# A GRU scan in rounds of eight steps held in PSUM rows, inside a one-core Trainium2 kernel

## The chip, the cores and the metric

The kernel runs on one core of a Trainium2 chip. The core has TensorE (PE, matmuls; PEld is its weight load), VectorE (DVE), ScalarE (ACT), GpSimd (POOL) and SyncE (SP, which only issues DMAs). The metric is the device time of one launch, in microseconds: before the change 546.05 us, the median of 3 runs (545.81 to 546.63).

## The reference

There are 4 sequences of 256 tokens with 256 features, all float32. The first layer's conditioner is a GRU over the tokens, whose hidden state starts from a given vector:

```
gi = x_t @ W_ih + b_ih ;  gh = h @ W_hh + b_hh          # 256 -> 3*256 each, split in r, z, n
r = sigmoid(i_r + h_r) ;  z = sigmoid(i_z + h_z)
n = tanh(i_n + r * h_n)
h = (1 - z) * n + z * h                                  # the output of step t and the state of t+1
```

On the GRU's outputs stands a mixture of 8 experts (top 2, 256 -> 128 -> 256) with a shared expert, whose result is added to x. The second layer is a causal convolution of four taps (the weights are the conditioning vectors), followed by another mixture of 8 small experts (top 2), added again. Only the GRU is sequential: 256 steps, each of which needs the state of the one before.

## The kernel before

The tokens are worked in 8 chunks of 32 steps (STEPS = 32, 4 sequences each, so 128 columns). Every engine has one program written by hand; its order is the order of the calls in `run(c, gru, pre, moe0, moe1)`, with semaphores between engines. In chunk c the GRU steps of c run, and between them stand pieces of other work: the input projections of chunk c+1 (`pre_part`), the first mixture of chunk c-1 (`moe0_part`) and the second layer of chunk c-2 (`moe1_part`). Two more iterations without GRU finish the last chunks. Below, "filler" is all PE work of a step that stands between that step's recurrent matmuls and the next step's.

One GRU step, before the change:

- PE (`gru_step`, L680) waits for the new h and issues, gate by gate (r, hn, z), 2 halves of the contraction x 4 "quads" = 8 matmuls. The stationary operand is h, 128 partitions x 4 columns (the four sequences), read from `hid` with a step of 6 elements. The moving operand is 64 columns of W_hh. Each quad writes 4 PSUM rows at partition 0, 32, 64 or 96, in its own strip of 32 array columns. Each float32 matmul has two weight loads and two MATMUL records in the trace.
- DVE transposes the 128x64 block of `ps_r` in blocks of 32x32 (L471, `turned_r`), which gives the gate as 128 partitions x (2 halves, 4 sequences) in the first 4 of 32 columns; it adds the input projection `gi_r` of the step (L475, `r_arg`); ACT takes the sigmoid (L381, into `cand_mul`). DVE transposes `ps_hn` (L479) into `cand_in`.
- DVE computes i_n + r * h_n for all 8 columns with one scan over 24 elements (L488): three slots for each value (b_hn with multiplier 0, h_n with multiplier 1, i_n with multiplier r). ACT takes tanh (L386).
- ACT takes the sigmoid of -z in rows (L383, `z_rows`), DVE transposes it (L493, `upd_mul`), and a scan of 24 elements (L503) makes the new h. POOL keeps copies (L339, L342).
- PE's `input_z` (L666), at the end of each step's PE work, writes the next step's i_z into `ps_z`: 4 matmuls with 4 columns of the identity as the stationary operand ("a selection": it picks the 4 rows of the step out of `gi_z`, which has time in its partitions). The recurrent z matmuls then accumulate on it. It waits until ACT has read `ps_z`.

Projections of the next chunk are formed in `ps_gi` and `ps_moe1`: `pre_rz` in 10 parts at the steps RZ_AT (L699 the z bias, L703 i_z with time in the rows, L708 i_r with features in the rows), `pre_in` at the steps 27 and 28. At the chunk's end ACT copies i_z (L353), places i_r with its bias (L358, two instructions) and i_n (L367, two). b_hn is written once into `cand_in` (L463).

Of the kernel before, what the change touches and what calls it, by code (L numbers as in the profile page):

```python
# [24 lines left out]
B = 4  # L25
# [14 lines left out]
CARRY = (TAPS - 1) * B  # L40


def build(nc, x_c, small_d, bias_d, w_ih_d, w_hh_d, r0_d, gu_d, dn_d, sg_d, su_d, sd_d, r1_d, d1_d, u1_d, out_c):
    with ExitStack() as ctx:
# [21 lines left out]
        r_bias = sb("r_bias", [P, HALVES])  # L66
# [12 lines left out]
        hid = [sb(f"hid{i}", [P, 3 * HB + 2]) for i in range(2)]  # L79
        turned_r = sb("turned_r", [P, BLOCK])  # L80
        r_arg = sb("r_arg", [P, HALVES, B])
        z_rows = sb("z_rows", [P, BLOCK])
        cand_mul = sb("cand_mul", [P, 3 * HB])
        cand_in = sb("cand_in", [P, (STEPS - 1) * 3 * HB + 3 * BLOCK])
        cand_out = sb("cand_out", [P, 3 * HB])
        upd_mul = sb("upd_mul", [P, 3 * BLOCK])
        gi_z = sb("gi_z", [P, D])
        gi_r = sb("gi_r", [P, HALVES, STEPS, B])
# [59 lines left out]
        r_arg_ready = sem("r_arg_ready")  # L148
# [9 lines left out]
        gi_z_ready = sem("gi_z_ready")  # L158
        gi_r_ready = sem("gi_r_ready")
# [34 lines left out]
        CLEARS, BIASES, POOL_CONSTS = 8, 2 + HALVES, 5  # L194
# [11 lines left out]
        def gate_out(ps, quad):  # L206
            return ps[QF * quad:QF * quad + B, 0:BLOCK].rearrange("p (c f) -> p c f", c=HALVES)
# [10 lines left out]
        def hid_slot(i, which):  # L218

            return slot(hid[i % 2][:, 2:2 + 3 * HB], 3, which)  # L220

        def turned_slot(buf, slots, i):

            return buf.rearrange("p (f c n) -> p c f n", c=HALVES, n=slots)[:, :, :, i]

# [3 lines left out]
        def step_slots(i, half):  # L229

            steps = cand_in[:, 0:STEPS * 3 * HB].rearrange("p (s b c n) -> p s b c n", s=STEPS, b=B, c=HALVES)
            return steps[:, :, :, half, i]
# [7 lines left out]
        def iterations(run):  # L240
            run(0, gru=True, pre=True, moe0=False, moe1=False)
            run(1, gru=True, pre=True, moe0=True, moe1=False)
            for c in range(2, CHUNKS - 1):
                run(c, gru=True, pre=True, moe0=True, moe1=True)
            run(CHUNKS - 1, gru=True, pre=False, moe0=True, moe1=True)
            run(CHUNKS, gru=False, pre=False, moe0=True, moe1=True)
            run(CHUNKS + 1, gru=False, pre=False, moe0=False, moe1=True)

# [98 lines left out]
        def _(act):  # L347
            def copy_gi_z(q):

                act.wait_ge(gi_summed, q + 1)  # L350
                if runs_after(q, 1):
                    act.wait_ge(gi_used, q)
                nc.scalar.activation(gi_z[:, :], ps_gi[:, 0:D], ACT.Copy).then_inc(gi_z_ready, 1)  # L353

            def place_gi_r(q):

                for half in range(HALVES):
                    nc.scalar.activation(  # L358
                        gi_r[:, half, :, :],
                        ps_gi[:, D + half * P:D + (half + 1) * P].rearrange("p (s b) -> p s b", b=B),  # L360
                        ACT.Identity, bias=r_bias[:, half:half + 1]).then_inc(gi_r_ready, 1)

            def place_in(q):

                act.wait_ge(in_summed, q + 1)
                for half in range(HALVES):
                    nc.scalar.activation(step_slots(2, half),  # L367
# [6 lines left out]
            copy_gi_z(0)  # L374
            place_gi_r(0)
            place_in(0)

            def gru_step(c, s):
                n = STEPS * c + s
                act.wait_ge(r_arg_ready, n + 1)  # L380
                nc.scalar.activation(slot(cand_mul[:, :], 3, 2), r_arg[:, :, :], ACT.Sigmoid).then_inc(cand_parts, 1)  # L381
# [4 lines left out]
                nc.scalar.activation(hid_slot(s, 1), slot(cand_out[:, :], 3, 2), ACT.Tanh).then_inc(upd_parts, 1)  # L386

            def run(c, gru, pre, moe0, moe1):
                for s in range(STEPS if gru else TAIL_STEPS):
# [49 lines left out]
                    if pre:  # L439
                        if s == STEPS - 2:  # L440
                            copy_gi_z(c + 1)
                        if s == STEPS - 1:
                            place_gi_r(c + 1)
# [5 lines left out]
        def _(dve):  # L449

            for part in (ps_r[:, 0:BLOCK], ps_hn[:, 0:BLOCK], ps_z[:, 0:BLOCK], cand_mul[:, :],
                         upd_mul[:, 0:3 * HB], hid[0][:, :], hid[1][:, :], x1[:, :, 0:CARRY]):
# [4 lines left out]
            nc.vector.tensor_tensor(r_bias[:, :], b_ir, b_hr, ALU.add).then_inc(biases_ready, 1)  # L457
            dve.wait_ge(cleared, CLEARS)
            nc.vector.memset(slot(cand_mul[:, :], 3, 1), 1.0).then_inc(masks_ready, 1)
            nc.vector.memset(slot(upd_mul[:, 0:3 * HB], 3, 1), -1.0).then_inc(masks_ready, 1)  # L460
            nc.vector.tensor_copy(hid_cols(0), cond).then_inc(h_ready, 1)  # L461
            for half in range(HALVES):
                nc.vector.tensor_copy(step_slots(0, half), b_hn[:, half:half + 1, None].to_broadcast([P, STEPS, B]))\  # L463
                  .then_inc(biases_ready, 1)
            dve.wait_ge(biases_ready, BIASES)
            dve.wait_ge(masks_ready, 2)
            dve.wait_ge(pool_const, POOL_CONSTS)

            def turn_rh(c, n, s):
                dve.wait_ge(r_summed, n + 1)  # L470
                nc.vector.transpose(turned_r[:, :], ps_r[:, 0:BLOCK]).then_inc(r_turned, 1)  # L471
                dve.wait_ge(r_turned, n + 1)
                if s == 0:
                    dve.wait_ge(gi_r_ready, HALVES * (c + 1))
                nc.vector.tensor_tensor(r_arg[:, :, :], halves_of(turned_r[:, :])[:, :, 0:B], gi_r[:, :, s, :],  # L475
                                        ALU.add)\
                  .then_inc(r_arg_ready, 1)
                dve.wait_ge(hn_summed, n + 1)
                nc.vector.transpose(turned_slot(cand_in[:, 3 * HB * s:3 * HB * s + 3 * BLOCK], 3, 1),  # L479
                                    halves_of(ps_hn[:, 0:BLOCK])).then_inc(cand_parts, 1)  # L480

            def candidate(c, n, s):
# [5 lines left out]
                nc.vector.tensor_tensor_scan(cand_out[:, :], cand_mul[:, :], cand_in[:, 3 * HB * s:3 * HB * (s + 1)],  # L488
# [6 lines left out]
            def update(n, s):  # L495
# [4 lines left out]
                if runs_after(n, 2):  # L500
                    dve.wait_ge(hist_kept, n - 1)

                nc.vector.tensor_tensor_scan(hid[(s + 1) % 2][:, 0:3 * HB], upd_mul[:, 0:3 * HB],  # L503
                                             hid[s % 2][:, 2:2 + 3 * HB], 0.0, ALU.mult, ALU.add).then_inc(h_ready, 1)
# [151 lines left out]
        def _(pe):  # L656
            def input_z(q, s):

                n = STEPS * q + s
                if s == 0:  # L660
                    pe.wait_ge(gi_z_ready, q + 1)

                if runs_after(n, 1):
                    pe.wait_ge(z_rows_ready, n)
                for quad in range(QUADS):
# [3 lines left out]
                if s == STEPS - 1:  # L669
                    last.then_inc(gi_used, 1)  # L670

            def gru_step(c, s):
# [12 lines left out]
            COLS = D // P  # L685
            PRE_PARTS = COLS + HALVES * COLS + HALVES * HALVES

            def pre_rz(q, j):

                if j == 0:  # L690

                    if runs_after(q, 1):
                        pe.wait_ge(gi_z_ready, q)
                        pe.wait_ge(gi_r_ready, HALVES * q)
# [3 lines left out]
                if k < 0:  # L698
                    nc.tensor.matmul(ps_gi[:, P * col:P * (col + 1)], ones[0:1, 0, :],  # L699
                                     z_bias[0:1, P * col:P * (col + 1)], start=(col == 0), stop=False,  # L700
                                     skip_group_check=True)
                elif k < HALVES:
# [211 lines left out]
```

## Time and profile before

| | |
|---|---|
| median of 3 runs | 546.05 us |
| the profiled execution's own time | 543.57 us |
| its span | 541.8 us |
| PE / PEld / DVE / ACT / POOL busy | 92% / 66% / 74% / 36% / 18% |
| granted TensorE clock | 1.0 in every stretch of the GRU |
| chain that ended last | DVE 38%, PE 36%, ACT 17%, issue 8% |

PE's busy time counts overlapping records as one stretch, and matmul ends are modelled, so 92% is not a full engine. The chain of waits follows back, from the last instruction, whatever released each instruction. "Issue" is time in which an engine waited for nothing that the profile shows. The timeline merges equal neighbouring instructions: "x16" is 16 records, and its length runs from the first start to the last end.

### The profile page before, as it was taken

How to read it: one execution, taken by the hardware profiler on the slowest of the kernel's cores; microseconds unless marked ns; L12 is line 12 of the kernel's file. 1: busy time of each engine (PE TensorE's matmuls, PEld its weight loads, DVE VectorE, ACT ScalarE, POOL GpSimd, SP SyncE). 2: the span in 40 equal slices, each digit the busy share in tenths (PEclk: the TensorE clock that was granted, in tenths of full speed). 3: DMA queues.
4: the chain of work that ended last, by engine and by line, in shares of the span. 5: the costliest groups of instructions: out<-in, count | busy, mean ns of one | idle time of the engine just before them, and what ended most of it. 6: DMA issues, size and time to landing. Idle time of an engine off the chain costs nothing.

```text
span 541.8 us, 35103 instructions
## 1 busy us (share of the span) xinstructions
PE 500.4 (92%) x15458; PEld 360.1 (66%) x15458; DVE 398.4 (74%) x1951; ACT 194.6 (36%) x994; POOL 100.2 (18%) x521
## 2 busy tenths in 40 slices
PE   8899899998999989999999989999899999999897
PEld 6555566666667667766677666766677666776576
DVE  2566667676888778777788778787787777787775
ACT  3222243333433333333433334343433334333331
POOL 1111111111111122111121112211121112211100
PEclk9999999999999999999999999999999999999999
DMA  6600000000000000000000000000000000000000
GB/s 187 237 4 4 4 23 5 4 4 14 15 4 5 14 24 4 4 4 13 25 4 5 5 22 15 4 4 15 23 5 4 5 13 15 4 4 5 22 4 19
DMA packets 6250, 10.79 MB, mean 20 GB/s; under 512 B 1105, under 2 KB 5457, under 8 KB 5842
## 3 DMA queue, kind: packets, MB, share of 16 engines
q1 hardware_dynamic: 6098, 8.55, 4.8%
q8 instruction: 121, 1.98, 1.5%
q14 instruction: 31, 0.25, 0.2%
HBM read 7.50 MB, written 1.05 MB: 16 GB/s over the span
## 4 chain that ended last, share of the span: by engine, by line
DVE 38%; PE 36%; ACT 17%; issue 8%; POOL 0%; POOLq 0%; DVEq 0%
PE ps_r L680 15%; DVE turned_r L471 9%; ACT hid L386 8%; ACT cand_mul L381 8%; DVE cand_out L488 8%; DVE r_arg L475 7%; DVE hid L503 6%; PE ps_gu L754 5%; DVE hidden L531 4%; DVE act_gate L520 4%; PE ps_z L666 2%; PE ps_z L680 2%; PE ps_hn L680 2%; PE ps_gu L828 2%; PE ps_gi L703 1%
## 5 line engine op out<-in xcount | busy, mean ns | idle before, releaser
L381 ACT ACTIVATE cand_mul<-r_arg 128x8 f32<-128x8 f32 x256 | 55.6, 217 | 266.9 <-DVE r_arg L475 266.3
L680 PE MATMUL ps_r<-w_hh,hid 128*4 128x64 f32 x4096 | 105.1, 220 | 34.9 <-DVE hid L503 23.3
L342 POOL TENSOR_TENSOR hist<-hid,ones 128x8 f32<-128x8 f32 x256 | 53.3, 208 | 412.9 <-DVE hid L503 412.9
L471 DVE STREAM_TRANSPOSE turned_r<-ps_r 128x64 f32<-128x64 f32 x256 | 63.4, 248 | 75.7 <-PE ps_r L680 73.7
L680 PEld LDWEIGHTS ps_r<-w_hh,hid 128*4 128x4 f32 x4096 | 57.8, 88 | 80.5 <-DVE hid L503 77.9
L680 PE MATMUL ps_hn<-w_hh,hid 128*4 128x64 f32 x4096 | 104.1, 219 | 0.0
L680 PE MATMUL ps_z<-w_hh,hid 128*4 128x64 f32 x4096 | 104.0, 219 | 0.0
L666 PE MATMUL ps_z<-gi_z,ident 128*4 128x64 f32 x2048 | 75.6, 219 | 0.1
L479 DVE STREAM_TRANSPOSE cand_in<-ps_hn 128x64 f32<-128x64 f32 x256 | 74.5, 291 | 0.0
L386 ACT ACTIVATE hid<-cand_out 128x8 f32<-128x8 f32 x256 | 55.7, 218 | 43.9 <-DVE cand_out L488 43.9
L503 DVE TENSOR_TENSOR_SCAN hid<-upd_mul,hid 128x24 f32<-128x24 f32 x256 | 53.2, 208 | 24.7 <-ACT hid L386 0.7
L680 PEld LDWEIGHTS ps_z<-w_hh,hid 128*4 128x4 f32 x4096 | 70.3, 87 | 0.0
L680 PEld LDWEIGHTS ps_hn<-w_hh,hid 128*4 128x4 f32 x4096 | 70.3, 87 | 0.0
L493 DVE STREAM_TRANSPOSE upd_mul<-z_rows 128x64 f32<-128x64 f32 x256 | 69.6, 272 | 0.0
L488 DVE TENSOR_TENSOR_SCAN cand_out<-cand_mul,cand_in 128x24 f32<-128x24 f32 x256 | 53.3, 208 | 18.9
L666 PEld LDWEIGHTS ps_z<-gi_z,ident 128*4 128x4 f32 x2048 | 28.4, 84 | 53.4 <-ACT z_rows L383 34.4
L339 POOL TENSOR_TENSOR hid<-hid,ones 128x8 f32<-128x8 f32 x256 | 56.6, 221 | 1.2 <-DVE hid L461 1.2
L383 ACT ACTIVATE z_rows<-ps_z 128x64 f32<-128x64 f32 x256 | 52.5, 205 | 0.0
L777 PE MATMUL ps_moe<-hidden_c,down 128*128 128x128 f32 x288 | 50.4, 298 | 0.0
L475 DVE TENSOR_TENSOR r_arg<-turned_r,gi_r 128x8 f32<-128x8 f32 x256 | 42.7, 167 | 8.8
L750 PE MATMUL ps_gu<-gate_up,hist 128*128 128x256 f32 x132 | 45.9, 430 | 0.0
L754 PE MATMUL ps_gu<-gate_up,hist 128*128 128x256 f32 x132 | 45.8, 429 | 0.0
(111 smaller groups left out, 481.3 us busy)
## 6 DMA issues: line engine op xcount, KB each, us to landing
gate_up<-in_gu SPq DMA_DIRECT2D x1, 2048.0 KB, 8.6
x_pre<-in_x_c SPq DMA_DIRECT2D x8, 128.0 KB, 2.1
down<-in_dn SPq DMA_DIRECT2D x1, 1024.0 KB, 9.5
x_res<-in_x_c SPq DMA_DIRECT2D x8, 128.0 KB, 3.0
out_c<-out_sb SPq DMA_DIRECT2D x8, 128.0 KB, 1.7
w_hh<-in_w_hh SPq DMA_DIRECT2D x1, 768.0 KB, 6.5
w_ih<-in_w_ih SPq DMA_DIRECT2D x1, 512.0 KB, 4.1
w_ih<-in_w_ih SPq DMA_DIRECT2D x1, 256.0 KB, 4.1
```

The costliest lines, as they stand in the source:

```text
L339: nc.gpsimd.tensor_tensor(hid_slot(s, 2), hid_slot(s, 0), ones[:, :, 0:B], ALU.mult)\
L381: nc.scalar.activation(slot(cand_mul[:, :], 3, 2), r_arg[:, :, :], ACT.Sigmoid).then_inc(cand_parts, 1)
L386: nc.scalar.activation(hid_slot(s, 1), slot(cand_out[:, :], 3, 2), ACT.Tanh).then_inc(upd_parts, 1)
L471: nc.vector.transpose(turned_r[:, :], ps_r[:, 0:BLOCK]).then_inc(r_turned, 1)
L475: nc.vector.tensor_tensor(r_arg[:, :, :], halves_of(turned_r[:, :])[:, :, 0:B], gi_r[:, :, s, :], ALU.add)\
L479: nc.vector.transpose(turned_slot(cand_in[:, 3 * HB * s:3 * HB * s + 3 * BLOCK], 3, 1), halves_of(ps_hn[:, 0:BLOCK])).then_inc(cand_parts, 1)
L488: nc.vector.tensor_tensor_scan(cand_out[:, :], cand_mul[:, :], cand_in[:, 3 * HB * s:3 * HB * (s + 1)], 0.0, ALU.mult, ALU.add).then_inc(a ...
L493: nc.vector.transpose(turned_slot(upd_mul[:, :], 3, 2), halves_of(z_rows[:, :])).then_inc(upd_parts, 1)
L503: nc.vector.tensor_tensor_scan(hid[(s + 1) % 2][:, 0:3 * HB], upd_mul[:, 0:3 * HB], hid[s % 2][:, 2:2 + 3 * HB], 0.0, ALU.mult, ALU.add).t ...
L666: last = nc.tensor.matmul(gate_out(ps_z, quad), ident[:, B * s:B * s + B], gate_cols(gi_z, None, 0, quad), start=True, stop=False, skip_gr ...
L680: last = nc.tensor.matmul(gate_out(ps, quad), hid_cols(s, k), gate_cols(w_hh, k, gate, quad), start=(gate != 1 and k == 0), stop=(k == HAL ...
L754: last = nc.tensor.matmul(gu_bank(u, gru)[:, 0:2 * I0], x[:, 1, :], gate_up[:, u, 1, :], start=False, stop=True)
```

## The change

All three gates now work in rounds of 8 steps (ROUND = QF // B = 8). A quad's full 32 PSUM rows hold 8 steps x 4 sequences.

- At the start of a round, `input_round` writes the inputs of 8 steps at once into a bank, with 32 columns of the identity as the stationary operand: 4 matmuls for r, 4 for z and 4 for hn's bias (from a new tile `hn_bias_rows`). `input_r` stands directly behind the recurrent matmuls of the round's last step and ahead of that step's filler, and waits for DVE's transpose of `ps_r`; `input_hn` and `input_z` stand behind the filler. The per-step `input_z` is gone.
- The recurrent matmuls always accumulate. Their stationary operand is now 128 x 32: h sits in the middle of a long tile of zeros (`hid`, 362 columns), and the step picks a window of 32 columns with a step of 6 elements, in which its own 4 columns are h and the other 28 are zeros.
- `r_arg` (L475) is gone: ACT's sigmoid reads the transposed r directly. `gi_r` and its two placements (L358) are gone.
- The candidate's scan has two slots for each value (h_n with its bias, multiplier 0; i_n, multiplier r): 16 elements instead of 24.
- i_r is formed like i_z, with time in the rows. `pre_rz` has 12 parts instead of 10: its first two are now r's bias, full 128x128 matmuls, then two z bias parts and eight projection parts; RZ_AT gains the steps 23 and 25. ACT copies the two halves of `ps_gi` at the steps 27 and 28. Two matmuls and a copy at the start turn hn's bias.

```diff
-        hid = [sb(f"hid{i}", [P, 3 * HB + 2]) for i in range(2)]
+        hid = [sb(f"hid{i}", [P, (2 * ROUND - 1) * HID + 2]) for i in range(2)]
...
+        def hid_in_round(i, k):
+
+            first = ROUND - 1 - i % ROUND
+            columns = hid[i % 2][:, HID * first + 2:HID * (first + ROUND) + 2]
+            return columns.rearrange("p (m c n) -> p c n m", c=HALVES, n=3)[:, k, 0, :]
...
-                act.wait_ge(r_arg_ready, n + 1)
-                nc.scalar.activation(slot(cand_mul[:, :], 3, 2), r_arg[:, :, :], ACT.Sigmoid).then_inc(cand_parts, 1)
+                act.wait_ge(r_turned, n + 1)
+                nc.scalar.activation(slot(cand_mul[:, :], 2, 1), of_step(halves_of(turned_r[:, :]), s), ACT.Sigmoid)\
+                  .then_inc(cand_parts, 1)
...
-                dve.wait_ge(r_turned, n + 1)
-                if s == 0:
-                    dve.wait_ge(gi_r_ready, HALVES * (c + 1))
-                nc.vector.tensor_tensor(r_arg[:, :, :], halves_of(turned_r[:, :])[:, :, 0:B], gi_r[:, :, s, :],
-                                        ALU.add)\
-                  .then_inc(r_arg_ready, 1)
...
-                nc.vector.tensor_tensor_scan(cand_out[:, :], cand_mul[:, :], cand_in[:, 3 * HB * s:3 * HB * (s + 1)],
+                nc.vector.tensor_tensor_scan(cand_out[:, :], cand_mul[:, :], cand_in[:, 2 * HB * s:2 * HB * (s + 1)],
                                              0.0, ALU.mult, ALU.add).then_inc(arg_ready, 1)
...
+            def input_r(q, rnd):
+
+                n = STEPS * q + ROUND * rnd
+                if rnd == 0:
+                    pe.wait_ge(gi_ready, GI_COPIES * (q + 1))
+                if runs_after(n, 1):
+                    pe.wait_ge(r_turned, n)
+                input_round(rnd, ps_r, gi_rz, 0)
...
+            def input_round(rnd, ps, rows, gate):
+
                 for quad in range(QUADS):
-                    last = nc.tensor.matmul(gate_out(ps_z, quad), ident[:, B * s:B * s + B],
-                                            gate_cols(gi_z, None, 0, quad), start=True, stop=False,
+                    last = nc.tensor.matmul(gate_round(ps, quad), ident[:, QF * rnd:QF * (rnd + 1)],
+                                            gate_cols(rows, None, gate, quad), start=True, stop=False,
                                             skip_group_check=True)
...
-                            last = nc.tensor.matmul(gate_out(ps, quad), hid_cols(s, k), gate_cols(w_hh, k, gate, quad),
-                                                    start=(gate != 1 and k == 0), stop=(k == HALVES - 1),
+                            last = nc.tensor.matmul(gate_round(ps, quad), hid_in_round(s, k),
+                                                    gate_cols(w_hh, k, gate, quad), start=False, stop=True,
...
-            RZ_AT = (1, 2, 4, 5, 7, 11, 13, 14, 16, 17)
+            RZ_AT = (1, 2, 4, 5, 7, 11, 13, 14, 16, 17, 23, 25)
...
                     if gru:
                         gru_step(c, s)
+                    if next_round:
+                        input_r(*after)
                     if moe0:
                         moe0_part(c - 1, s, gru)
...
-                    if gru and s < STEPS - 1:
-                        input_z(c, s + 1)
-                    elif pre:
-                        input_z(c + 1, 0)
+                    if next_round:
+                        input_hn(*after)
+                        input_z(*after)
```

## Rows read from the trace of the kernel before

**Rows 1.** The page's chain that ended last: shares of the span.

```profile
DVE 38%; PE 36%; ACT 17%; issue 8%; POOL 0%; POOLq 0%; DVEq 0%
PE ps_r L680 15%; DVE turned_r L471 9%; ACT hid L386 8%; ACT cand_mul L381 8%; DVE cand_out L488 8%; DVE r_arg L475 7%; DVE hid L503 6%; PE ps_gu L754 5%; DVE hidden L531 4%; DVE act_gate L520 4%; PE ps_z L666 2%; PE ps_z L680 2%; PE ps_hn L680 2%; PE ps_gu L828 2%; PE ps_gi L703 1%
```

**Rows 2.** One line's instructions, L503: count, ns min/median/max, first and last start.

```profile
L503 DVE TENSOR_TENSOR_SCAN hid<-upd_mul,hid x256: 206/208/209, 11.7 to 514.7; 128x24 f32<-128x24 f32 x128
```

**Rows 3.** Timeline, one step: start us, length us, engine, line, tiles, count.

```profile
200.00 0.41 PE L680 MATMUL ps_r<-w_hh,hid 128*4 128x64 f32 x16 [0.24 <-DVE hid L503]
...
200.23 0.41 PE L680 MATMUL ps_hn<-w_hh,hid 128*4 128x64 f32 x16
...
200.45 0.41 PE L680 MATMUL ps_z<-w_hh,hid 128*4 128x64 f32 x16
200.48 0.25 DVE L471 STREAM_TRANSPOSE turned_r<-ps_r 128x64 f32<-128x64 f32 x1 [0.53 <-PE ps_r L680]
200.76 0.17 DVE L475 TENSOR_TENSOR r_arg<-turned_r,gi_r 128x8 f32<-128x8 f32 x1
...
200.79 0.70 PE L750 MATMUL ps_gu<-gate_up,hist 128*128 128x256 f32 x2
200.85 0.29 DVE L479 STREAM_TRANSPOSE cand_in<-ps_hn 128x64 f32<-128x64 f32 x1
200.97 0.22 ACT L381 ACTIVATE cand_mul<-r_arg 128x8 f32<-128x8 f32 x1
201.08 0.20 ACT L383 ACTIVATE z_rows<-ps_z 128x64 f32<-128x64 f32 x1
201.21 0.21 DVE L488 TENSOR_TENSOR_SCAN cand_out<-cand_mul,cand_in 128x24 f32<-128x24 f32 x1
201.34 0.27 DVE L493 STREAM_TRANSPOSE upd_mul<-z_rows 128x64 f32<-128x64 f32 x1
...
201.42 0.29 PE L666 MATMUL ps_z<-gi_z,ident 128*4 128x64 f32 x8
201.46 0.22 ACT L386 ACTIVATE hid<-cand_out 128x8 f32<-128x8 f32 x1 [0.17 <-DVE cand_out L488]
201.71 0.21 DVE L503 TENSOR_TENSOR_SCAN hid<-upd_mul,hid 128x24 f32<-128x24 f32 x1
...
201.97 0.41 PE L680 MATMUL ps_r<-w_hh,hid 128*4 128x64 f32 x16 [0.26 <-DVE hid L503]
```

**Rows 4.** Groups by line and form: busy us, mean ns of one, idle before.

```profile
L680 PEld LDWEIGHTS ps_r<-w_hh,hid 128*4 128x4 f32 x4096 | 57.8, 88 | 80.5 <-DVE hid L503 77.9 <-issue 1.5
...
L475 DVE TENSOR_TENSOR r_arg<-turned_r,gi_r 128x8 f32<-128x8 f32 x256 | 42.7, 167 | 8.8
...
L666 PEld LDWEIGHTS ps_z<-gi_z,ident 128*4 128x4 f32 x2048 | 28.4, 84 | 53.4 <-ACT z_rows L383 34.4 <-issue 3.0
...
L703 PEld LDWEIGHTS ps_gi<-w_ih,x_pre 128*128 128x128 f32 x64 | 10.4, 191 | 1.2
```

**Rows 5.** Timeline of the start, PEld: parts of the first projections.

```profile
5.86 0.75 PEld L699 LDWEIGHTS ps_gi<-z_bias,ones 1*128 1x128 f32 x4 [0.65 <-issue]
6.74 0.97 PEld L703 LDWEIGHTS ps_gi<-w_ih,x_pre 128*128 128x128 f32 x8
```

**Rows 6.** Timeline of PE in step 7 of chunk 3, a round's last.

```profile
215.41 0.29 PE L666 MATMUL ps_z<-gi_z,ident 128*4 128x64 f32 x8
215.74 0.41 PE L680 MATMUL ps_r<-w_hh,hid 128*4 128x64 f32 x16
```

**Rows 7.** The same in step 23 of chunk 3.

```profile
246.66 0.29 PE L666 MATMUL ps_z<-gi_z,ident 128*4 128x64 f32 x8
247.20 0.41 PE L680 MATMUL ps_r<-w_hh,hid 128*4 128x64 f32 x16 [0.24 <-DVE hid L503]
```

**Rows 8.** Timeline of PE in the heaviest step of a chunk.

```profile
202.76 0.70 PE L754 MATMUL ps_gu<-gate_up,hist 128*128 128x256 f32 x2
...
203.38 0.48 PE L699 MATMUL ps_gi<-z_bias,ones 1*128 1x128 f32 x2
...
203.80 0.29 PE L666 MATMUL ps_z<-gi_z,ident 128*4 128x64 f32 x8
```

More of the change, by code:

```diff
@@ L218, in hid_slot, with hid_part, of_step @@
         def hid_slot(i, which):
-            return slot(hid[i % 2][:, 2:2 + 3 * HB], 3, which)
+            return slot(hid_part(i, 2), 3, which)
+        def hid_part(i, first):
+            at = (ROUND - 1) * HID + first
+            return hid[i % 2][:, at:at + 3 * HB]
+        def hid_in_round(i, k):
+            first = ROUND - 1 - i % ROUND
+            columns = hid[i % 2][:, HID * first + 2:HID * (first + ROUND) + 2]
+            return columns.rearrange("p (m c n) -> p c n m", c=HALVES, n=3)[:, k, 0, :]
         def turned_slot(buf, slots, i):
             return buf.rearrange("p (f c n) -> p c f n", c=HALVES, n=slots)[:, :, :, i]
+        def of_step(turned, i):
+            at = B * (i % ROUND)
+            return turned[:, :, at:at + B]
         def halves_of(block):
@@ L229, in step_slots @@
         def step_slots(i, half):
[L231 removed]
+            steps = cand_in[:, :].rearrange("p (s b c n) -> p s b c n", s=STEPS, b=B, c=HALVES)
             return steps[:, :, :, half, i]
@@ L347, in _, with copy_gi @@
         def _(act):
[L348 to L361, printed above, removed]
+            def copy_gi(q, gate):
+                if gate == 0:
+                    act.wait_ge(gi_summed, q + 1)
+                    if runs_after(q, 1):
+                        act.wait_ge(gi_used, q)
+                nc.scalar.activation(gi_rz[:, D * gate:D * (gate + 1)], ps_gi[:, D * gate:D * (gate + 1)],
+                                     ACT.Copy).then_inc(gi_ready, 1)
             def place_in(q):
@@ L366, in place_in @@
                 for half in range(HALVES):
-                    nc.scalar.activation(step_slots(2, half),
+                    nc.scalar.activation(step_slots(1, half),
                                          ps_moe1[:, half * P:(half + 1) * P].rearrange("p (s b) -> p s b", b=B),
@@ L373, in _ @@
             nc.scalar.activation(table_warm[:, :], b_in[:, 0:1], ACT.Sigmoid)
-            copy_gi_z(0)
-            place_gi_r(0)
+            act.wait_ge(hn_bias_turned, 1)
+            nc.scalar.activation(hn_bias_rows[:, :], ps_t[:, 0:D], ACT.Copy).then_inc(hn_bias_ready, 1)
+            for gate in range(GI_COPIES):
+                copy_gi(0, gate)
             place_in(0)
@@ L833, in run @@
                 for s in range(STEPS if gru else TAIL_STEPS):
+                    rnd, left = divmod(s + 1, ROUND)
+                    after = (c, rnd) if rnd < ROUNDS else (c + 1, 0)
+                    next_round = gru and left == 0 and after[0] < CHUNKS
                     if gru:
                         gru_step(c, s)
+                    if next_round:
+                        input_r(*after)
                     if moe0:
@@ L861, in _ @@
             pe.wait_ge(cleared, CLEARS)
+            for half in range(HALVES):
+                last = nc.tensor.matmul(ps_t[:, P * half:P * (half + 1)], hn_bias[:, half, :], ident[:, :],
+                                        start=(half == 0), stop=True, skip_group_check=True)
+            last.then_inc(hn_bias_turned, 1)
             for j in range(COLS):
@@ L869, in _ @@
                 pre_in(0, j, None)
+            input_hn(0, 0)
+            input_r(0, 0)
             input_z(0, 0)
```

110 lines of the change are left out of this document (60 added, 50 removed).

## The prediction, made before the changed kernel had run

> **What bounds the kernel now.** I read the page's chain of waits first. It is a round trip between PE, DVE and ACT: DVE 38%, PE 36%, ACT 17% [rows 1], and its lines are those of a GRU step. Then the line of the state update: 256 of them start between 11.7 and 514.7 us [rows 2], so a step takes 503.0 / 255 = 1.97 us. 11.7 us lie ahead of the first update and 27.1 us of the 541.8 us span behind the last. What a step costs is the question; the rest is small.
>
> The timeline of one step gives that period in seven hops, start to start [rows 3]: recurrent r matmuls to the transpose of r 0.48, to r_arg 0.28, to ACT's sigmoid 0.21, to the candidate's scan 0.24, to tanh 0.25, to the update 0.25, to the next r matmuls 0.26. Sum 1.97, so the step is bound by this chain alone. Three things lie beside it and could take over:
> - hn: its transpose starts at 0.85 after the r matmuls, directly behind r_arg, and has ended at 1.14; the scan starts at 1.21 [rows 3].
> - z: z_rows 1.08 to 1.28, its transpose 1.34 to 1.61, the update 1.71 [rows 3].
> - PE's filler. With `input_z` behind it, the filler ends where L666 starts: 1.42 after the r matmuls in the step shown [rows 3]; read from the next r matmuls backwards, 1.97 - 0.33 = 1.64 in step 7 [rows 6], 1.97 - 0.54 = 1.43 in step 23 [rows 7], and 203.80 - 201.97 = 1.83 in the heaviest step [rows 3, 8]. Even this one doesn't delay the next state.
>
> **Part 1, r_arg goes.** ACT now follows the transpose of r. A DVE result reached ACT 0.04 after its end (0.17 long, 0.21 start to start), so the transpose of 0.25 is followed after 0.29 where 0.28 + 0.21 = 0.49 stood [rows 3]. That is -0.20 us a step. What is late next is hn. Its transpose needs the hn matmuls. r's were issued over 0.23 and the transpose followed at 0.48, so 0.25 later; hn's are issued by 0.45, so hn can start at 0.70 [rows 3]. It takes 0.29 and, with 0.03 for a hop, lets the scan start at 1.02; the r path lets it start at 0.48 + 0.29 + 0.24 = 1.01. So hn takes back 0.01.
>
> **Part 2, the scan of 16 elements.** A scan of 24 takes 208 ns [rows 2], an addition of 8 elements 167 [rows 4]: the 16 elements between them account for 41 ns at most, so 8 fewer save 0 to 0.02; I take -0.015.
>
> **Part 3, weight loads of 32 columns instead of 4.** This is the open cost; no load of 32 columns into a strip is in the trace. A load of 4 columns takes 84 to 88 ns, one of 128 takes 191 [rows 4]: 103 / 124 = 0.83 ns a column, so 28 more columns are +23 ns a load. Is a load exposed? In the run of full 128x128 matmuls, 8 loads span 0.97 us: (0.97 - 0.19) / 7 = 0.111 us each [rows 5], where 128 columns take 0.107 to load and the two passes of 128 moving columns as long again at the same rate (the 16 matmuls of a gate pass 16 x 64 columns in 0.23 us, four strips at a time [rows 3]). So loading hides behind the matmul before it, and only the first is exposed. If the strips load beside one another as they multiply beside one another, a group of four matmuls (0.23 / 4 = 0.057) hides a load of 0.027 and the cost is +0.023 on r, hn and z alike. Besides, loads from `hid`, with a step of 6 elements, take 88 ns against 84 for the identity's neighbouring columns [rows 4], 1 ns a column, which for 28 more would be another +0.028. Bounds of the exposed part: 0 to 0.05; I take +0.04, near the upper one because the nearest row is this very operand. Bounds on the whole are much wider, see the rivals.
>
> Sum for a step: -0.20 + 0.01 - 0.015 + 0.04 = -0.165, a period of 1.80. z: its matmuls end 0.22 behind hn's, ACT can start at 0.70 + 0.22 + 0.04 = 0.96, z_rows ends at 1.16, the transpose runs 1.20 to 1.47, the update comes at 1.80 - 0.26 = 1.54. Hidden, with 0.04 to spare. DVE's and ACT's fillers stand between an update and the next r transpose, a distance (0.26 + 0.48) that doesn't shrink, so they stay hidden. 256 x 0.165 = **-42.2 us**.
>
> **Part 4, PE at the ends of rounds.** Removed: `input_z` in 7 of 8 steps, which lay in idle time: worth nothing. Added in the steps 7, 15, 23, 31: `input_r` waits for the transposed r, 0.48 + 0.04 + 0.25 + 0.03 = 0.80, where the z matmuls have been issued by 0.69. It issues 8 records, 0.11 us. Queued behind it is the whole filler, which starts 0.22 later (0.91 against 0.69), and behind the filler come `input_hn` and `input_z`, 2 x 0.11. With the 0.04 of part 3, PE is ready for the next r matmuls 0.22 + 0.22 + 0.04 = 0.48 after the present end of the filler. Step 7: 1.64 + 0.48 = 2.12, so +0.32 over 1.80. Step 23 gets one more projection part, two records of 0.111: 1.43 + 0.22 + 0.48 = 2.13, +0.33. Step 31, like step 23 but without that: 1.91, +0.11. Step 15 lies between these; I take the middle, +0.21. Sum 0.97 a chunk, 0.86 in the last: **+7.6 us** (0 if something gives PE the time back, 9 at most, if step 15 is like step 7).
>
> **Part 5, the rest.** Two of the bias parts (one row, L699) fall in steps that already hold expert matmuls; one such step ends its filler at 1.83 [rows 8], plus 0.04: +0.07 over 1.80, 2 steps x 7 chunks = **+1.0**. The r bias parts cost less than these did. Start: PE runs its bias parts without a break, 0.88 for four records [rows 5]; four records of r bias and four of hn's turn at 0.111 are 0.9, a change of operand shape some 0.1, the rounds' inputs 0.23 more than z's alone: **+1.25** (0 if the weights of the GRU land later than that; 1.5 if DVE's longer bias operations show). ACT's copies move from the chunk's last step to 27 and 28 and lose the two placements: nothing, ACT is 36% busy. No DMA is moved. The tail doesn't change.
>
> **Sum:** 543.57 (the profiled execution; span 541.8) - 42.2 + 7.6 + 1.0 + 1.25 = 511.2 us. The median of the runs is 2.5 above that execution: **513.7 us**, 5.9% faster.
>
> **Rivals.**
> - A. The four strips' loads don't run beside one another. For: nothing in the trace shows two large loads at once. Against: the matmuls of four strips demonstrably do. Each of a gate's 16 records then costs its load, 0.0266, and a gate 0.43 instead of 0.23. The r transpose comes 0.24 later, z's last matmul 0.64 later: z_rows 1.57 to 1.77, its transpose 1.81 to 2.08, the update at 2.11, a period of 2.37: +0.40 x 256 = +102. A round's last step then ends its filler 0.64 later too, and the three inputs take 0.21 each: +22 us in all. Time about 543.6 + 102 + 22 + 2 + 2.5 = 672 us. It decides from the point where a strip's load outlasts the group of four matmuls in front of it: with p for the pace of a group, hn is ready at 0.70 + p + 7 x (p - 0.057), and the step is as long as now, rounds included, once the scan starts at 1.18. That is at p = 0.068. Any pace above it is slower than before.
> - B. The loads run beside one another, but the widely spaced reads make them a little longer than the group: p = 0.065. hn ready at 0.82, scan at 1.14, period 1.89 (z: 0.96 + 0.08 = 1.04, hidden). 256 x 0.08 = -20, + 10 as above: about 536 us.
> - C. The exposed load costs nothing and the round's ends half of what I charge: 256 x 0.205 = -52.5, + 5: about 499 us.
> - D. The change frees nothing, because z or a filler already ends within 0.02 of the chain. Against it: z's transpose ends 0.10 ahead of the update [rows 3]. About 546 + 8 = 554 us.
>
> On A, the Trainium skill speaks with two voices. "TensorE: Matmul & The Clock Gate", section "Step-by-step: what each phase is for", says that PE reads the streaming operand through one port and the weights through one other, and that a load's time goes with its columns; one port for all strips would make A true. "TensorEngine Tiling (Array Packing)", section "Key Properties", says that tiles load and multiply in parallel, by which the forecast stands. No row here decides between them. That a load's time goes with its columns, the trace agrees with (84 against 191 ns).
>
> **How the numbers follow.** Forecast 0.60, A 0.14, B 0.12, C 0.09, D and other 0.05. My forecast's own bounds run from 503 (exposed load 0: -10) to 522 (a slower scan start of 0.02 and the upper terms of parts 4 and 5). With B and C in, the range is 498 to 539; A lies outside it. A measurement of this kernel tells 0.2% from nothing. Faster: forecast, C, most of B and a little of the rest = 0.80; within 0.2%: 0.03 (paces near 0.068); slower: A, D and B's edge = 0.17.
>
> **What the changed profile would show.** Part 1: ACT's sigmoid 0.29 after the start of r's transpose, and the scan released by hn's transpose or the sigmoid within 0.02 of each other. Part 2: the scan at 190 to 208 ns. Part 3: loads of 110 to 140 ns, 16 matmuls of a gate still issued over 0.23; over 0.27 or more, B or A is at work, and z's transpose would then release the update. Part 4: steps of some 2.1 us at 7 and 23 of each chunk, the rest 1.80. I would be wrong in the step if the update's starts were 1.75 or 1.85 apart; wrong in the sign if a gate's matmuls spread beyond 16 x 0.017.

## The result, and the profile after the change

The changed kernel runs in **530.46 us** (median of 4 runs, 528.91 to 530.81) against 545.93 for the kernel before (4 runs): a ratio of 0.9717, 95% interval 0.9702 to 0.9731. It is 2.8% faster, where 5.9% was forecast: the sign was right, and so was the mechanism of the gain (r_arg's step gone from the chain); its size was about half, because the wider weight loads cost more than they were priced at. The time lies inside the stated range, next to the rival B. The profiled execution took 530.34 us with a span of 528.6; the comparison below sets it against the 543.57 of before.

The chain that ended last, from the page of the changed kernel (shares of the span, by engine and by line):

```profile
DVE 55%; PE 39%; issue 6%; ACT 0%; POOL 0%; POOLq 0%; DVEq 0%
PE ps_r L714 19%; DVE cand_in L492 12%; DVE upd_mul L506 11%; DVE turned_r L489 10%; DVE cand_out L501 8%; DVE hid L517 7%; PE ps_gu L859 3%; DVE hidden L545 3%; DVE act_gate L534 2%; PE ps_hn L714 2%; PE ps_z L714 2%; PE ps_moe L808 2%; PE ps_gu L785 2%; PE ps_hn L701 2%; PE ps_r L701 1%
```

ACT had 17% of the chain [rows 1] and now has none; the transposes of hn (L492) and z (L506), which were not among the lines shown before, have 23%. The two waits that lay beside the old chain have become the chain. That ACT has none must not be read as "ACT no longer matters": z's transpose follows the scan on its engine without idle time, so the chain puts it down to the scan, but by the medians the scan starts at 1.12, z's sigmoid ends at 1.26 and the transpose starts at 1.29. Where the sigmoid is early, the transpose starts 0.11 behind the scan (the run with half of z, below). It is the sigmoid that it waits for here.

The update's line, to be set beside [rows 2]:

```profile
L517 DVE TENSOR_TENSOR_SCAN hid<-upd_mul,hid x256: 207/208/209, 12.5 to 501.4; 128x24 f32<-128x24 f32 x128
```

So 488.9 us lie between the first and the last update instead of 503.0 (-14.1), the first comes 0.8 later (11.7 to 12.5), and 27.2 us follow the last, as before. An ordinary step of the changed kernel, from its timeline (start us, length us, engine, line, operation, tiles, shapes, count), beside [rows 3]:

```profile
221.83 0.33 PEld L714 LDWEIGHTS ps_r<-w_hh,hid 128*32 128x32 f32 x16 [0.25 <-DVE hid L517]
221.83 0.47 PE L714 MATMUL ps_r<-w_hh,hid 128*32 128x64 f32 x16
...
222.12 0.42 PE L714 MATMUL ps_hn<-w_hh,hid 128*32 128x64 f32 x16
...
222.37 0.25 DVE L489 STREAM_TRANSPOSE turned_r<-ps_r 128x64 f32<-128x64 f32 x1 [0.22 <-PE ps_r L714]
222.37 0.43 PE L714 MATMUL ps_z<-w_hh,hid 128*32 128x64 f32 x16
222.63 0.30 DVE L492 STREAM_TRANSPOSE cand_in<-ps_hn 128x64 f32<-128x64 f32 x1
222.66 0.22 ACT L399 ACTIVATE cand_mul<-turned_r 128x8 f32<-128x8 f32 x1 [0.22 <-DVE turned_r L489]
...
222.87 0.23 ACT L402 ACTIVATE z_rows<-ps_z 128x64 f32<-128x64 f32 x1
222.96 0.19 DVE L501 TENSOR_TENSOR_SCAN cand_out<-cand_mul,cand_in 128x16 f32<-128x16 f32 x1
223.13 0.30 DVE L506 STREAM_TRANSPOSE upd_mul<-z_rows 128x64 f32<-128x64 f32 x1
223.18 0.22 ACT L405 ACTIVATE hid<-cand_out 128x8 f32<-128x8 f32 x1
...
223.46 0.21 DVE L517 TENSOR_TENSOR_SCAN hid<-upd_mul,hid 128x24 f32<-128x24 f32 x1
...
223.72 0.27 PE L714 MATMUL ps_r<-w_hh,hid 128*32 128x64 f32 x1
```

The step takes 1.89 instead of 1.97, not 1.80. The hn matmuls begin 0.29 after r's and z's 0.54 after, where it was 0.23 and 0.45 [rows 3]. The r transpose starts at 0.54 instead of 0.48, hn's at 0.80, right behind it. The scan that should come at 1.06 comes at 1.13 (1.12 in the median). And z's transpose ends at 1.60, after which the update follows at 1.63.

The weight loads say why the gates are spread. Groups by line and form of the changed kernel (busy us, mean ns of one, idle before), beside [rows 4]:

```profile
L714 PEld LDWEIGHTS ps_r<-w_hh,hid 128*32 128x32 f32 x4096 | 86.4, 144 | 92.5 <-DVE hid L517 91.1
...
L714 PEld LDWEIGHTS ps_hn<-w_hh,hid 128*32 128x32 f32 x4096 | 91.0, 147 | 0.0
...
L402 ACT ACTIVATE z_rows<-ps_z 128x64 f32<-128x64 f32 x256 | 57.4, 224 | 0.7
...
L701 PEld LDWEIGHTS ps_r<-gi_rz,ident 128*32 128x32 f32 x256 | 5.3, 108 | 0.8
```

A load of 32 neighbouring columns (the identity, L701) takes 108 ns, as the forecast's 84 + 23 said. The same 32 columns with a step of 6 elements take 144 to 147. Set against the 88 of a load of 4 [rows 4], that is 56 to 59 ns more, where the forecast had 51 as the upper bound and took 40.

### The profile page after: what moved, and what is told of

Read it like the earlier page. It is cut to its first block, busy times and chain, and to the rows that moved or that the text cites. A ratio compares the mean times of both kernels' runs of the same rounds, so it can differ in the third digit from the quotient of the medians.

```text
span 528.6 us, 32343 instructions
## 1 busy us (share of the span) xinstructions
PE 489.0 (93%) x14218; PEld 391.1 (74%) x14218; DVE 401.3 (76%) x1693; ACT 230.4 (44%) x987; POOL 100.5 (19%) x521
## 4 chain that ended last, share of the span: by engine, by line
DVE 55%; PE 39%; issue 6%; ACT 0%; POOL 0%; POOLq 0%; DVEq 0%
PE ps_r L714 19%; DVE cand_in L492 12%; DVE upd_mul L506 11%; DVE turned_r L489 10%; DVE cand_out L501 8%; DVE hid L517 7%; PE ps_gu L859 3%; DVE hidden L545 3%; DVE act_gate L534 2%; PE ps_hn L714 2%; PE ps_z L714 2%; PE ps_moe L808 2%; PE ps_gu L785 2%; PE ps_hn L701 2%; PE ps_r L701 1%
## 5 line engine op out<-in xcount | busy, mean ns | idle before, releaser
L714 PEld LDWEIGHTS ps_r<-w_hh,hid 128*32 128x32 f32 x4096 | 86.4, 144 | 92.5 <-DVE hid L517 91.1
L399 ACT ACTIVATE cand_mul<-turned_r 128x8 f32<-128x8 f32 x256 | 55.4, 217 | 222.5 <-DVE turned_r L489 222.1
L714 PE MATMUL ps_r<-w_hh,hid 128*32 128x64 f32 x4096 | 119.9, 234 | 33.2 <-DVE hid L517 28.2
L714 PE MATMUL ps_z<-w_hh,hid 128*32 128x64 f32 x4096 | 111.6, 225 | 0.0
L714 PE MATMUL ps_hn<-w_hh,hid 128*32 128x64 f32 x4096 | 111.1, 226 | 0.0
L714 PEld LDWEIGHTS ps_z<-w_hh,hid 128*32 128x32 f32 x4096 | 91.2, 146 | 0.0
L714 PEld LDWEIGHTS ps_hn<-w_hh,hid 128*32 128x32 f32 x4096 | 91.0, 147 | 0.0
L492 DVE STREAM_TRANSPOSE cand_in<-ps_hn 128x64 f32<-128x64 f32 x256 | 76.3, 298 | 0.7
L506 DVE STREAM_TRANSPOSE upd_mul<-z_rows 128x64 f32<-128x64 f32 x256 | 75.3, 294 | 0.0
L501 DVE TENSOR_TENSOR_SCAN cand_out<-cand_mul,cand_in 128x16 f32<-128x16 f32 x256 | 49.1, 192 | 8.9
L859 PE MATMUL ps_gu<-ones,ident 128*128 128x256 f32 x122 | 39.5, 426 | 2.2 <-POOL before L350 2.2
L808 PEld LDWEIGHTS ps_moe<-hidden_c,down 128*128 128x128 f32 x288 | 37.6, 190 | 4.7
```

The source lines that it names most:

```text
L399: nc.scalar.activation(slot(cand_mul[:, :], 2, 1), of_step(halves_of(turned_r[:, :]), s), ACT.Sigmoid)\
L492: nc.vector.transpose(turned_slot(cand_in[:, at:at + 2 * BLOCK], 2, 0), halves_of(ps_hn[:, 0:BLOCK])).then_inc(cand_parts, 1)
L506: nc.vector.transpose(turned_slot(upd_mul[:, :], 3, 2), halves_of(z_rows[:, :])).then_inc(upd_parts, 1)
L714: last = nc.tensor.matmul(gate_round(ps, quad), hid_in_round(s, k), gate_cols(w_hh, k, gate, quad), start=False, stop=True, skip_group_che ...
L808: last = nc.tensor.matmul(ps_moe0[:, half * P:(half + 1) * P], down[:, u, half * P:(half + 1) * P], hidden0_c[u % 2][:, :], start=(u == 0 ...
```

## The experiments

To compare them, I give for each run the medians over all 256 steps that the traces show, measured from the first r matmul: the start of z's last matmul, the start of the scan, and the period. Four of the kernels leave out a part of the computation (the identity's columns: h doesn't enter the gates; four columns: the rows of the other steps of a round get no recurrent part; without r_arg: no input projection of r; half of z) and were timed once each; the others compute everything and have four or five runs.

| kernel | stationary operand | z's last | scan | period | time, us |
|---|---|---|---|---|---|
| before | 4 columns, step 6 | 0.637 | 1.211 | 1.967 | 545.93 |
| changed | 32, step 6 | 0.745 | 1.122 | 1.888 | 530.46 |
| identity's columns | 32, neighbours | 0.658 | 1.054 | 1.794 | 509.66 |
| four columns | 4, step 6 | 0.637 | 1.032 | 1.773 | 504.83 |
| copy for hn and z | 32, step 6 for r alone | 0.718 | 1.113 | 1.854 | 522.40 |
| rounds of 4 | 16, step 6 | 0.658 | 1.053 | 1.794 | 515.99 |
| without r_arg (kernel before) | 4, step 6 | 0.637 | 1.032 | 1.788 | 504.43 |
| half of z | 32, step 6 | 0.621 | 1.125 | 1.864 | 525.20 |
| late inputs, rounds of 8 | 32, step 6 | 0.744 | 1.120 | 1.886 | 527.35 |
| late inputs, rounds of 4 | 16, step 6 | 0.658 | 1.053 | 1.794 | 508.90 |

**What the spacing of the columns costs.** The theory after the result, P for pace: a load of 32 widely spaced columns outlasts the group of four matmuls that should hide it, so each group takes 0.062 instead of 0.056, and z's last matmul comes 0.11 late. The rival R: ACT and DVE are slower because all 32 rows of a block now hold values.

```diff
-    last = nc.tensor.matmul(gate_round(ps, quad), hid_in_round(s, k),
+    last = nc.tensor.matmul(gate_round(ps, quad), ident[:, QF * k:QF * (k + 1)],
```

> The changed kernel, but the recurrent matmuls take 32 neighbouring columns of the identity as their stationary operand instead of the window of h with a step of 6 elements (so h doesn't enter the gates; everything else, the wait for h too, stays). Theory P (pace): a strip's load of 32 widely spaced columns takes about 0.063 us and outlasts the group of four matmuls (0.057), so z's last matmul comes 0.11 late, and z's sigmoid and transpose start on a wait instead of right behind their predecessors. Then here: loads 108 to 110 ns instead of 144, a gate issued over 0.225, z's last matmul at 0.66 to 0.67, z_rows back at 205 ns and z's transpose at 272, a period of 1.80, and about 508 to 513 us. Theory R (rows full of data): ACT and DVE are slower because all 32 rows now hold values; z_rows stays at 224 and the transposes at 294 ns, only the exposed 0.036 goes: a period of 1.85, about 521 us.

Measured: 509.66 us, period 1.794. Its loads, by line and form:

```profile
L714 PEld LDWEIGHTS ps_r<-w_hh,ident 128*32 128x32 f32 x4096 | 69.8, 109 | 93.0 <-DVE hid L517 91.6
...
L402 ACT ACTIVATE z_rows<-ps_z 128x64 f32<-128x64 f32 x256 | 57.1, 223 | 0.5 <-PE ps_z L714 0.4
```

The loads, z's last matmul (0.658), the period and the time are those of P. One detail of P is wrong: z_rows stays at 223 ns and z's transpose at 294. That is no vindication of R either, as the run without r_arg (below) shows: it has the old, nearly empty rows and also takes 224 and 293. What those 20 ns are, the run with half of z shows.

**The load's cost taken away altogether.** The recurrent matmuls read h alone and write rows 0 to 3:

```diff
-    last = nc.tensor.matmul(gate_round(ps, quad), hid_in_round(s, k),
+    last = nc.tensor.matmul(gate_round(ps, quad)[0:B, :, :], hid_cols(s, k),
```

> The changed kernel with stationary operands of 4 columns as before the change, accumulated into rows 0 to 3 of each strip (the other steps of a round get no recurrent part). Theory P: r's transpose back at 0.48 after the r matmuls, z's last matmul at 0.64, the period 1.77 to 1.79, about 503 to 508 us, 0.02 to 0.03 below the run with the identity. Theory R: 1.83 or more.

Measured: 504.83 us, period 1.773, r's transpose at 0.477. The 28 further columns, if they lie side by side, cost 0.021 a step (1.794 - 1.773), the +0.023 of the prediction; their spacing costs another 0.094 (1.888 - 1.794), of which the prediction had 0.017 (0.04 - 0.023).

**Part 1 alone, in the kernel before.** r_arg is left out and with it the input projection of r:

```diff
-                dve.wait_ge(r_turned, n + 1)
...
-                nc.vector.tensor_tensor(r_arg[:, :, :], halves_of(turned_r[:, :])[:, :, 0:B], gi_r[:, :, s, :],
...
-                act.wait_ge(r_arg_ready, n + 1)
-                nc.scalar.activation(slot(cand_mul[:, :], 3, 2), r_arg[:, :, :], ACT.Sigmoid)
+                act.wait_ge(r_turned, n + 1)
+                nc.scalar.activation(slot(cand_mul[:, :], 3, 2), halves_of(turned_r[:, :])[:, :, 0:B], ACT.Sigmoid)
```

> The kernel before with part 1 alone: r_arg is left out and ACT's sigmoid reads the transposed r (the input projection of r is left out). Prediction's part 1: -0.19 to -0.20 a step, hn's transpose at 0.70 after the r matmuls, period 1.77 to 1.78, about 495 to 499 us. Rival: hn's transpose can't overlap r's and needs its own 0.29 after a start at 0.75 to 0.79, so the gain is only 0.11 to 0.14: period 1.83 to 1.86, 511 to 519 us.

Measured: 504.43 us; hn's transpose at 0.700, the scan at 1.032, period 1.788. From its timeline:

```profile
202.59 0.24 DVE L471 STREAM_TRANSPOSE turned_r<-ps_r 128x64 f32<-128x64 f32 x1
202.80 0.30 DVE L473 STREAM_TRANSPOSE cand_in<-ps_hn 128x64 f32<-128x64 f32 x1
202.86 0.22 ACT L381 ACTIVATE cand_mul<-turned_r 128x8 f32<-128x8 f32 x1 [1.06 <-DVE turned_r L471]
```

hn's transpose starts 0.21 after r's, which is 0.24 long: the two do overlap, and the rival that each needs its own full time falls. Part 1 is right to a hundredth: the scan gained 0.179, forecast 0.19. So did the period. The total is 5 us above the expectation. A part of that are steps that last 1.85 to 1.94 and not 1.79, most of them those with the one-row bias parts: their filler, which ended at 1.83 [rows 8], is now the limit.

**Which path sets the step.** Theory Z: z's last matmul + 1.137 is the period. Rival N: the path over hn's transpose, the scan and tanh sets it.

```diff
-                    for k in range(HALVES):
+                    for k in range(1 if gate == 1 else HALVES):
```

> The changed kernel without the second half of the contraction of gate z (8 of z's 16 records left out; r and hn whole). Theory Z (the z path sets the step): z's last matmul comes at 0.62 instead of 0.745, the z path would allow 0.62 + 1.14 = 1.76, and the other path, over hn's transpose, the scan (1.12), tanh and 0.03 + 0.265, takes over at 1.86: period 1.86, about 523 us. Rival N (the path over hn's transpose sets the step already, z only happens to end with it): period 1.885 to 1.89, 529 to 530 us.

Measured: period 1.864; one run, 525.2 us, 2 above the expectation. Theory Z holds: the z path gives way by 0.024, then the other takes over, at 1.86 as expected. So two paths end within 0.024 of each other, and both hang on PE's pace. The table says the same in another way. In the kernels with a scan of 16 elements and early enough z, the period is the scan's start + 0.74 (0.739 to 0.741 with the identity's columns, four columns, the copy, rounds of 4 and half of z), which is the path over hn, the scan and tanh. Only the changed kernel (and its version with late inputs) has 0.766: there z ends last. The sum "z's last matmul + 1.137" fits the other kernels because their z path ends together with that of hn; it does not show by itself which of the two binds. This run also settles the 20 ns. Its groups by line and form:

```profile
L506 DVE STREAM_TRANSPOSE upd_mul<-z_rows 128x64 f32<-128x64 f32 x256 | 69.3, 271 | 0.0
...
L402 ACT ACTIVATE z_rows<-ps_z 128x64 f32<-128x64 f32 x256 | 53.1, 208 | 0.3 <-PE ps_z L714 0.3
```

and one of its steps:

```profile
222.62 0.22 ACT L399 ACTIVATE cand_mul<-turned_r 128x8 f32<-128x8 f32 x1 [1.12 <-DVE turned_r L489]
222.73 0.20 ACT L402 ACTIVATE z_rows<-ps_z 128x64 f32<-128x64 f32 x1
222.92 0.19 DVE L501 TENSOR_TENSOR_SCAN cand_out<-cand_mul,cand_in 128x16 f32<-128x16 f32 x1
223.03 0.27 DVE L506 STREAM_TRANSPOSE upd_mul<-z_rows 128x64 f32<-128x64 f32 x1
```

Where z is ready early, its sigmoid starts 0.11 behind the one before it and takes 205 to 208 ns, and its transpose, 0.11 behind the scan, takes 271, with all rows full. In the changed kernel they start 0.21 and 0.17 behind their predecessors, after a wait, and take 224 and 294. The same work is 0.02 longer for an instruction that had to wait than for one that stood queued right behind another.

**A copy with neighbouring columns.** POOL copies each new h into a zero-padded tile whose columns are neighbours; hn and z read this, r still reads the spaced window.

```diff
+                nc.gpsimd.tensor_tensor(lane[n % 2][:, :, at:at + B], hid_cols(n), ones[:, :, 0:B], ALU.mult)
...
+                    if gate == 2:
+                        pe.wait_ge(lane_ready, n + 1)
...
-                                                    hid_in_round(s, k)
+                                                    hid_in_round(s, k) if gate == 0 else lane_in_round(s, k),
```

> The changed kernel with rounds of 8; POOL copies each new h into a tile of neighbouring columns (0.21 us, in time for the second gate), and the hn and z matmuls read this copy; r still reads the window with a step of 6 elements. Theory P: r unchanged (transpose at 0.54), hn and z at a pace of 0.057, z's last matmul at 0.70 to 0.71, period 1.84 to 1.85, 518 to 521 us. Rival: the copy comes too late or POOL's third operation delays the others, and hn starts after 0.25: z's last matmul at 0.74 or later, 530 us or more.

Measured: 522.40 us (ratio to before 0.9572, 0.9550 to 0.9593), period 1.854. Its loads, by line and form:

```profile
L739 PEld LDWEIGHTS ps_z<-w_hh,lane 128*32 128x32 f32 x4096 | 76.4, 110 | 0.1
...
L739 PEld LDWEIGHTS ps_hn<-w_hh,lane 128*32 128x32 f32 x4096 | 70.6, 109 | 0.6 <-issue 0.6
```

The copy holds the same values as `hid` and is as freshly written, and its loads take 109 to 110 ns: it is the spacing that costs the time, not that the operand is a constant in the run with the identity. r is unchanged (transpose at 0.538). z's matmuls, all with hidden loads of 110 ns, now follow hn's in 0.223 (0.495 to 0.718) where they took 0.249 (0.496 to 0.745): for z the pace is gone, as P says. hn's last matmul is no earlier than without the copy (0.495). What hn gains by its shorter loads it loses at its start: its first load begins 0.283 after r's first, where it was 0.233, because it waits for the copy. This is the rival's late copy, in a small measure. The time is 1.4 us above what P expected, z's last matmul 0.008 above. P holds for the pace; the first load of r stays exposed.

**Shorter rounds.** A load of 16 columns should hide whatever its spacing.

```diff
-ROUND = QF // B
+ROUND = 4
```

> The changed kernel with rounds of 4 steps: stationary operands of 16 columns (step of 6 elements as before), 64 rounds instead of 32. What the runs so far say: the period is z's last matmul + 1.137 (0.745, 0.658, 0.637 gave 1.888, 1.794, 1.773), and a strip's load hides if it is shorter than 0.057. A column costs 0.83 + 1.1 ns, so a load of 16 lasts about 0.031: hidden, 0.03 exposed. Theory P: loads 115 ns, z's last matmul at 0.66 to 0.67, a period of 1.80 in ordinary steps, -22 us; each round's end costs 0.2 to 0.35 over 1.80 and there are twice as many, +8 to +10: 516 to 520 us. Rival (every wide operand stretches the gates, by half for half the columns): z's last matmul at 0.69, period 1.83, 524 to 528 us.

Measured: 515.99 us (0.9452, 0.9428 to 0.9476). Its loads, by line and form:

```profile
L714 PEld LDWEIGHTS ps_z<-w_hh,hid 128*16 128x16 f32 x4096 | 75.6, 107 | 0.1
```

107 ns instead of 146, z's last matmul at 0.658, a period of 1.794: the same step as with 32 neighbouring columns, although h keeps its spacing and there are twice as many rounds. Of the two cures that leave nothing out it is the better one. With rounds of 2 steps and all inputs behind the filler:

> Rounds of 2 steps (8 columns), inputs behind the filler. Theory P: the period of an ordinary step 1.78 to 1.79, 0.01 below rounds of 4, and a round's end in every second step: 16 more ends of 0.05 to 0.2 in each chunk minus what the shorter load gives, 516 to 524 us, above rounds of 4. Rival (fewer exposed columns weigh more than the rounds' ends): below rounds of 4, 505 to 509 us.

524.25 us (0.9604, 0.9559 to 0.9648); the loads are down to 92 ns and z's last matmul to 0.644, but every second step now carries 12 input matmuls: between updates, the steps without them last 1.78 and those with them 1.97 (medians). The rounds' ends outweigh the load, as P said; the time is 0.25 us beyond the upper edge of its range.

**The wait at a round's end.** `input_r` moves behind the filler, in rounds of 8 and in rounds of 4:

```diff
-                    if next_round:
-                        input_r(*after)
                     if moe0:
...
                     if next_round:
+                        input_r(*after)
                         input_hn(*after)
```

> The changed kernel with input_r behind the filler, ahead of input_hn and input_z, so that the filler no longer waits for the transposed r. Theory P (the prediction's part 4): each round's end loses the 0.22 in front of the filler and gains 0.11 behind it: -0.11 at the steps 7, 15, 23 and some of it at 31, about -0.4 a chunk, -2.5 to -3.5 us against the changed kernel, 527 to 528 us. Rival W (the wait costs nothing because the filler's consumers or the operand change set the end): within 1 us of the changed kernel's 530.5 us.

> Rounds of 4 steps, and input_r behind the filler as in the run that gave 527.4. Theory P: period 1.80, rounds' ends 0 to 0.21 over it, 509 to 513 us, 5 to 8 below the same rounds with input_r in front of the filler. Rival W (at the shorter period the wait is no longer the limit of the rounds' ends): within 2 us of that run.

Measured: 527.35 us (0.9683, 0.9656 to 0.9711) in rounds of 8. The interval overlaps that of the changed kernel's (0.9702 to 0.9731), so the times alone don't settle it, but the traces show a gain of 3 us: from the first to the last update 485.8 us against 488.9, by the update's line of the run with late inputs:

```profile
L517 DVE TENSOR_TENSOR_SCAN hid<-upd_mul,hid x256: 206/208/209, 12.4 to 498.3; 128x24 f32<-128x24 f32 x128
```

It comes from where it was expected. From update to update, the steps 7, 15, 23 and 31 of a chunk last 2.06, 1.94, 2.07 and 1.88 instead of 2.15, 2.02, 2.15 and 2.00 (medians over the chunks): 0.08 to 0.12 each, 0.38 a chunk, 3.0 in all. In rounds of 4 it is 508.9 us (0.9323, 0.9302 to 0.9343) against 515.99, a gain clear of both intervals, even under the 509 to 513 expected. This version, which leaves nothing out, is **6.8% faster than the kernel before** and 4% faster than the change as made.

## Why the prediction was right and where it failed

- **Part 1 (r_arg, -0.20, hn next).** Right. ACT's sigmoid starts 0.284 after r's transpose (825 - 541 ns by the medians), forecast 0.29; alone, the part brings 0.179 of the forecast 0.19.
- **Part 2 (the scan of 16).** Right: 192 ns instead of 208 by the trace, -0.016 against -0.015. On a step bound by z it buys nothing, but it keeps the other path 0.024 below.
- **Part 3 (loads of 32 columns). This is the term that failed: it priced the load only where it is exposed and put the hidden loads of hn and z at nothing.** The exposed part was nearly right: r's second group of matmuls starts 0.107 after the first instead of 0.059, so 0.048 is exposed, forecast 0.04 with an upper bound of 0.05. What I left undone was to carry the same number into the hidden loads. With 27 ns for the columns and 28 to 32 for their spacing, the load in a strip comes to 55 to 59 ns by my own figures, and the group that hides it is 57 long. I wrote this criterion down in rival A and the case of a slightly longer load in rival B, but took the neighbouring columns' 27 ns for the forecast. Measured, a group takes (0.745 - 0.247) / 8 = 0.062, from r's last matmul to z's, so hn is issued by 0.50 and z by 0.745, not by 0.45 and 0.68. The step's 0.064 over the forecast on hn's path are 0.042 by which hn's last matmul comes later than forecast (0.016 of it lost by the end of r, 0.026 in hn) and some 0.02 by which its transpose starts later behind it and the scan later behind the transpose.
- **"Hidden, with 0.04 to spare" (z).** The second half of the miss. The forecast z path used the durations of instructions that stood in a queue, 0.20 and 0.27; behind a wait they take 0.224 and 0.294. With z's matmuls 0.07 later than assumed, this put the update at 1.62 instead of 1.54. By itself the path over hn would have given 1.86 (the run with half of z). Together: 1.80 + 0.064 by hn and the scan + 0.024 by z = 1.888. Over the 255 intervals between updates these 0.088 are 22.4 us, more than the whole difference of 19.1 between the forecast for this execution (511.2) and its 530.34. Some 3.3 went the other way: parts 4 and 5 show 1.1 less than forecast, the start 0.3, and about 1.9 are steps of before that were longer than its median of 1.967, which the mean of 1.97 had carried into the forecast.
- **Part 4 (the ends of rounds).** Right in mechanism and place. PE in step 7 of chunk 3, beside [rows 6]:

```profile
208.35 0.48 PE L714 MATMUL ps_r<-w_hh,hid 128*32 128x64 f32 x16 [0.17 <-DVE hid L517]
...
209.19 0.32 PE L701 MATMUL ps_r<-gi_rz,ident 128*32 128x64 f32 x8
209.44 0.70 PE L785 MATMUL ps_gu<-gate_up,hist 128*128 128x256 f32 x2
```

  input_r starts at 0.84 (forecast 0.80, plus the late r) and the filler at 1.09, where an ordinary step has it at 0.90: a delay of 0.19, forecast 0.22. The next r matmuls come at 210.54, a step of 2.19 against a forecast 2.12. As the ordinary step is longer than forecast, less of this shows: all that lies above 255 steps of 1.888 is 488.9 - 481.4 = 7.5 us, where parts 4 and 5 had 8.6. The wait itself is worth 0.08 to 0.12 an end, forecast 0.11; in this step 0.10, as the run with late inputs has 2.09:

```profile
207.18 0.47 PE L714 MATMUL ps_r<-w_hh,hid 128*32 128x64 f32 x16 [0.17 <-DVE hid L517]
...
209.27 0.43 PE L714 MATMUL ps_r<-w_hh,hid 128*32 128x64 f32 x16
```

  Two details were off: step 31 lasts 2.00 where 1.91 was forecast, and the steps with the one-row bias parts (4 and 5) 1.93 and 1.97 where 1.87 was.
- **Part 5.** The first update came 0.8 later, forecast 1.25 less the shorter first step, 1.1. A pause of 1.1 us in one step of the first chunk of before (3.06 between updates) isn't in the changed trace (2.04), but others of 1 to 2.3 us stand at or beside that place in the runs without r_arg and with rounds of 4 and 2. Its cause is open, and a difference of 1 to 2 us between two kernels can come from it.
- **Rivals.** A is excluded: four strips load at the same time, since 16 loads that each cost 27 ns or more for their columns are issued in 0.25. That the strips would share one port was only my reading: no page of the Trainium skill that the prediction cites says so. B named the mechanism, and its pace of 0.065 against the measured 0.062 gave 536 against 530.5. With the measured pace, rival A's formula gives hn ready at 0.70 + 0.062 + 7 x 0.005 = 0.80, the scan at 1.12 and a period of 1.86, which is the path over hn as measured. That B's period of 1.89 equals the measured one is in part luck: B put the scan at 1.14 and z hidden, the runs have the scan at 1.12 and z 0.024 on top. (The pace from which the change would be slower comes out of that formula at 0.070, not 0.068.) It had 12% where the arithmetic at hand would have justified the greater part. C and D fall.

## What to carry to other kernels

When an operand becomes wider, price it twice: once where it is exposed, and once against the work that is supposed to hide it; a hidden cost that crosses its cover, here by about 6 ns, is paid at every repetition, here eight times a step on the last gate. When a wait is taken off a chain, work out the neighbours that ended just before it with the durations that they have after a wait, not with those that they have in a queue. A batch size has a price on both sides: rounds of 4 steps beat rounds of 8 by more than the change itself had gained over the kernel before, once the input matmuls stood where they wait for nothing.

## What the runs showed of the hardware

- A weight load's time goes with its columns and with their spacing. With a step of 6 elements (24 bytes): 88 ns for 4 columns, 92 for 8, 107 for 16, 144 to 147 for 32; with neighbouring columns 108 to 110 for 32 and 191 for 128. The spacing costs 35 to 38 ns at 32 columns. This one spacing alone was measured. Loads of up to 110 ns stay hidden behind a group of four matmuls over the four strips (a group every 0.056 us); loads of 144 to 147 stretch it to 0.062.
- Loads into the four 32-column strips run beside one another: with 109 ns loads of 32 columns, the 16 records of a gate are still issued over 0.22 us. By the rule of the Trainium skill's "TensorEngine Tiling (Array Packing)", section "Key Properties", different tiles load and multiply in parallel; the trace agrees.
- The same activation took 205 to 208 ns when it started 0.11 behind another on its engine and 223 to 224 when it started on a wait; the same transpose 271 and 294. What an instruction spends on starting seems to overlap with its predecessor only if it stands right behind it; the runs show the two durations, not the cause.
